# Query rows as three bf16 parts, bf16 transposed one-hots, and a gather ring of twenty steps in a graph-transformer layer

## The diff under test

The node phase writes each tile's query rows as three bf16 parts (ScalarE rounds, GpSimd subtracts) to a DRAM tensor, and while the step tables are built they are loaded into `slots`, whose rows grow from 260 to 384 fp32 words. The transposed one-hot is bf16, and each query product is three bf16 matmuls that accumulate in PSUM. The ring of gathered steps has 20 places in place of 24, that of weighted rows four in place of three, and the step rows are broadcast in halves of four steps. The loops of the edge phase hold five chunks in each turn in place of three.

```diff
 VH = HD + 1
 SLOT = H * VH
 ROW = D + SLOT
-RING = 3
+RING = 5
+KVR = 20
+WR = 4
+QP = 3
+PITCH = QP * D // 2
+QL = 10
...
+
+    def add_slots(self, ctx, nc):
+
+
+        self.slots = ctx.enter_context(nc.sbuf_tensor("slots", [P, NT + 1, PITCH], F32))
...
                 sp.dma_start(xt[:, g.b, :, :],
                              x[ds(g.i * (2 * P), 2 * P), :].rearrange("(t p) d -> p t d", p=P)).then_inc(s_x[g.b], 16)
+            def store_q(n, b):
+                sp.wait_ge(s_lo, n + 1)
+                sp.dma_start(q_d[ds(n * P, P), :], qp[:, b, :, :].rearrange("p a d -> p (a d)")).then_inc(s_qo[b], 16)
+
             def store_qm(n, b):
                 sp.wait_ge(s_qm, n + 1)
...
                 dve.wait_ge(s_g[0], n + 1)
-                dve.tensor_tensor(c.slots[:, ds(n + 1, 1), 0:D].rearrange("p a d -> p (a d)"),
-                                  pqk[0:P, 0:D], bias[:, 0, :], ALU.add)
+                wait(dve, s_rest, n - 1)
+                dve.tensor_tensor(qf[:, j, :], pqk[0:P, 0:D], bias[:, 0, :], ALU.add).then_inc(s_qf, 1)
                 wait(dve, s_kvo[j], 16 * g.i)
                 dve.tensor_tensor(kv[:, j, 0:D], pqk[0:P, D:2 * D], bias[:, 1, :], ALU.add).then_inc(s_qk, 1)
...
                 wait(pool, s_vs, n - 1)
                 pool.tensor_tensor(xnb[:, j, :], xn[:, g.b, j, :], bias[:, 3, :], ALU.add).then_inc(s_xnb, 1)
+            def q_rest(n, j):
+
+                pool.wait_ge(s_hi, n + 1)
+                wait(pool, s_lo, n - 1)
+                pool.tensor_tensor(qr[:, j, :], qf[:, j, :], qp[:, j, 0, :], ALU.subtract).then_inc(s_rest, 1)
+
+            def q_low(n, j):
+
+                pool.wait_ge(s_mid, n + 1)
+                pool.tensor_tensor(qp[:, j, 2, :], qr[:, j, :], qp[:, j, 1, :], ALU.subtract).then_inc(s_lo, 1)
+
...
                 with_bias(g, 1)
+                if g.within(1, NGR):
+                    q_low(2 * g.i - 1, 1)
+                q_rest(2 * g.i, 0)
                 if g.within(0, NGR - 1):
                     reciprocal_root(g.plus(1))
                 mixq(2 * g.i, 0, g.i)
                 if g.within(0, NGR - 1):
                     with_bias(g.plus(1), 0)
+                q_low(2 * g.i, 0)
+                q_rest(2 * g.i + 1, 1)
             reciprocal_root(Group(0, 0))
             pool.wait_ge(s_b, 64)
             with_bias(Group(0, 0), 0)
             group_bodies(pool, body)
             mixq(NT - 1, 1, NGR - 1)
+            q_low(NT - 1, 1)
         @block.scalar
         def _(act):
...
+            def q_high(g, n, j):
+
+                act.wait_ge(s_qf, n + 1)
+                if g.within(1, NGR):
+                    act.wait_ge(s_qo[j], 16 * g.i)
+                act.activation(qp[:, j, 0, :], qf[:, j, :], ACT.Copy).then_inc(s_hi, 1)
+
+            def q_middle(n, j):
+                act.wait_ge(s_rest, n + 1)
+                act.activation(qp[:, j, 1, :], qr[:, j, :], ACT.Copy).then_inc(s_mid, 1)
+
             def body(g):
                 for j in range(2):
                     n = 2 * g.i + j
                     if j == 0 or g.within(0, NGR - 1):
                         keep_turned(n + 1, 1 - j)
+                    if j or g.within(1, NGR):
...
-    def place(self, s):
-
-        return (self.off * SPC + s) % RING
+    def place(self, s, ring):
+
+        return (self.off * SPC + s) % ring
+
+    def lap(self, s, ring):
+
+        return RING * SPC // ring * self.i + (self.off * SPC + s) // ring
...
         body(Chunk(0, c))
-    turns = (NCH - 2 * RING) // RING
-    with eng.Fori(1, turns + 1) as i:
+    turns = NCH // RING - 1
+    with eng.Fori(1, turns) as i:
         for u in range(RING):
             body(Chunk(i, u))
-    for c in range(RING * (turns + 1), NCH + 2):
+    for c in range(RING * turns, NCH + 2):
+        body(Chunk(0, c))
+
+
+def chunk_turns(eng, body):
+
+
+    for c in range(RING):
+        body(Chunk(0, c))
+    with eng.Fori(1, NCH // RING - 1) as i:
+        for u in range(RING):
+            body(Chunk(i, u))
+    for c in range(NCH - RING, NCH):
         body(Chunk(0, c))
...
             sp.wait_ge(s_out, 16)
+        @block.scalar
+        def _(act):
+            q_rows = q_d.rearrange("(g t p) d -> g p t d", t=NT // QL, p=P)
+            for g in range(QL):
+                for lo, hi in ((0, 112), (112, P)):
+                    act.dma_start(c.slots[lo:hi, 1 + g * (NT // QL):1 + (g + 1) * (NT // QL), :].bitcast(BF16),
+                                  q_rows[g, lo:hi, :, :]).then_inc(s_q, 16)
+            act.wait_ge(s_q, 16 * 2 * QL)
+
         @block.vector
         def _(dve):
             cnt = Count(dve, s_v)
+            dve.memset(c.slots[:, 0, 0:SLOT], 0.0)
             dve.memset(ones[:, :], 1.0)
             dve.memset(raw[0:1, 2, 0, 0:1], -1).then_inc(s_set, 1)
             for a, fill in enumerate((N, 0, -1, -1)):
...
-        kv = sb("kv", [EP, RING, SPC, 2, ROW])
+        kv = sb("kv", [EP, KVR, 2, ROW])
         idx = sb("idx", [EP, RING, T], I32)
-        rb = sb("rb", [128, RING, SPC, EG], BF16)
+        rb = sb("rb", [128, 2, SPC // 2, EG], BF16)
         oh = sb("oh", [EP, OR, 2, P])
-        ohT = sb("ohT", [P, OR, 2, EP])
+        ohT = sb("ohT", [P, OR, 2, EP], BF16)
         prod = sb("prod", [EP, 2, D])
         score = sb("score", [EP, RING, H, T])
         masked = sb("masked", [EP, H, T])
...
         scale = sb("scale", [P, H])
-        wv = sb("wv", [EP, RING, 2, SLOT])
+        wv = sb("wv", [EP, WR, 2, SLOT])
         pq = [ps(f"pq{b}") for b in range(2)]
         pa = [ps(f"pa{b}") for b in range(2)]
...
-        s_gath = [[sem(f"rows_in{r}_{s}") for s in range(SPC // 2)] for r in range(RING)]
+        s_gath = [sem(f"rows_in{r}") for r in range(KVR // 2)]
...
+        s_rb = [sem(f"steprows_in{r}") for r in range(2)]
         block = ctx.enter_context(nc.Block())
         @block.sync
         def _(sp):
             def load_rows(k):
-
-                wait(sp, S["onehotT"], (k.c - RING + 1) * SPC)
-                sp.dma_start(rb[:, k.ring, :, :].rearrange("p s e -> p (s e)"),
-                             st.row_d[ds(k.c * SPC, SPC), :].rearrange("s e -> (s e)").partition_broadcast(128)
-                             ).then_inc(s_rb[k.ring], 16)
-
-            for r in range(RING):
-                load_rows(Chunk(0, r))
-            turns = (NCH - RING) // RING
-            with sp.Fori(1, turns + 1) as i:
-                for u in range(RING):
-                    load_rows(Chunk(i, u))
-            for k in range(RING * (turns + 1), NCH):
-                load_rows(Chunk(0, k))
+                for u in range(2):
+
+                    wait(sp, S["onehotT"], k.c * SPC - SPC // 2 + u * (SPC // 2))
+                    sp.dma_start(rb[:, u, :, :].rearrange("p s e -> p (s e)"),
+                                 st.row_d[ds(k.c * SPC + u * (SPC // 2), SPC // 2), :].rearrange("s e -> (s e)")
+                                 .partition_broadcast(128)).then_inc(s_rb[u], 16)
+
+            chunk_turns(sp, load_rows)
         @block.gpsimd
         def _(pool):
             def gather(k):
                 for s in range(SPC):
-
-                    wait(pool, S["weighted"], (k.c - RING) * SPC + s + 1)
+                    r = k.place(s, KVR)
+
+                    wait(pool, S["weighted"], k.c * SPC + s - KVR + 1)
                     if s == 0:
                         pool.wait_ge(S["idx_staged"], k.c + 1)
                     pool.sem_inc(S["gather_go"], 1)
                     for j in range(2):
                         pool.indirect_dma_start(
-                            out=kv[:, k.ring, s, j, :], out_offset=None, in_=kv_d[:, :],
+                            out=kv[:, r, j, :], out_offset=None, in_=kv_d[:, :],
                             in_offset=bass.IndirectOffsetOnAxis(ap=idx[:, k.ring, 2 * s + j:2 * s + j + 1], axis=0)
-                        ).then_inc(s_gath[k.ring][s // 2], 16)
-
-            for k in range(RING):
-                gather(Chunk(0, k))
-            turns = (NCH - RING) // RING
-            with pool.Fori(1, turns + 1) as i:
-                for u in range(RING):
-                    gather(Chunk(i, u))
-            for k in range(RING * (turns + 1), NCH):
-                gather(Chunk(0, k))
+                        ).then_inc(s_gath[r // 2], 16)
+
+            chunk_turns(pool, gather)
         @block.vector
         def _(dve):
...
             def onehotT(k, s):
-                dve.wait_ge(s_rb[k.ring], 16 * k.turn + 16)
+                dve.wait_ge(s_rb[s // (SPC // 2)], 16 * k.c + 16)
                 wait(dve, S["query_rows"], k.c * SPC + s - OR + 1)
-                dve.tensor_scalar(ohT[:, s % OR, :, :], rb[0:P, k.ring, s, :].rearrange("p (j e) -> p j e", j=2),
+                dve.tensor_scalar(ohT[:, s % OR, :, :], rb[0:P, s // (SPC // 2), s % (SPC // 2), :].rearrange("p (j e) -> p j e", j=2),
                                   c.lane[0:P, 0:1], None, ALU.is_equal).then_inc(S["onehotT"], 1)
             def stage_idx(k):
...
```

(51 more changed lines are left out.)

## The program it belongs to

```python
q = (x @ Wq + bq).reshape(n, H, D)          # n = 6250, H = 4, D = 64
k = (x @ Wk + bk).reshape(n, H, D)
v = (x @ Wv + bv).reshape(n, H, D)
qi = q[dst]
kj = k[src]
vj = v[src]
alpha = jnp.sum(qi * kj, axis=-1) / jnp.sqrt(jnp.float32(D))
m = jax.ops.segment_max(alpha, dst, num_segments=n)
ex = jnp.exp(alpha - m[dst])
denom = jax.ops.segment_sum(ex, dst, num_segments=n)
a = ex / (denom[dst] + 1e-16)
out = jax.ops.segment_sum(a[..., None] * vj, dst, num_segments=n)
```

## Baseline

| stretch of the span (us) | length | PE busy | DVE busy | ACT busy | POOL busy | PE clock | DMA share |
|---|---|---|---|---|---|---|---|
| 0 to 205 (node projections) | 205 | 184.57 | 115.97 | 39.68 | 53.60 | 1.00 | 0.33 |
| 410 to 480 (step tables, first gathers) | 70 | 42.78 | 32.66 | 0.31 | 20.62 | 0.72 | 0.35 |
| 480 to 1000 (edge steps) | 520 | 415.52 | 483.78 | 357.31 | 349.57 | 0.96 | 0.70 |
| 1000 to 1500 (edge steps) | 500 | 400.35 | 464.94 | 351.79 | 320.37 | 0.97 | 0.67 |
| whole span | 2730.2 | 2174.8 | 2083.8 | 1314.6 | 1421.7 | 0.94 | |

### Profiler output for the unedited kernel

One profiled execution on the slowest core, in us unless ns is written; L12 is line 12 of the kernel. 1 busy time (PEld: TensorE's weight loads), 2 busy tenths in 40 slices (PEclk: granted clock), 3 DMA queues, 4 the chain that ended last, 5 costly groups with the idle time before them and its releaser, 6 DMA issues. The chain is left out here.

```text
span 2730.2 us, 51332 instructions
## 1 busy us (share of the span) xinstructions
PE 2174.8 (80%) x9168; PEld 1496.5 (55%) x9169; DVE 2083.8 (76%) x6464; ACT 1314.6 (48%) x4776; POOL 1421.7 (52%) x1563
## 2 busy tenths in 40 slices
PE   7999956787887777877778778748999999388880
PEld 3555443555555555555555455527888887266660
DVE  4666534999999999999999999945888887444446
ACT  1222220577776677666777677753444443122220
POOL 2222202776666666666666666403777777244440
PEclk9999987899999999999999999979999999599995
DMA  3333303776666666666666666423221222233338
GB/s 103 104 102 104 96 24 101 236 231 195 192 195 200 198 193 191 195 197 201 194 191 194 205 199 200 137 85 110 70 76 58 75 70 63 62 96 97 100 84 288
DMA packets 196244, 390.09 MB, mean 143 GB/s; under 512 B 41501, under 2 KB 113453, under 8 KB 196065
## 3 DMA queue, kind: packets, MB, share of 16 engines
q0 software_dynamic: 97024, 259.51, 33.6%
q1 hardware_dynamic: 91026, 121.99, 14.2%
q10 hardware_dynamic: 8015, 6.92, 0.8%
HBM read 326.99 MB, written 61.11 MB: 142 GB/s over the span
## 5 line engine op out<-in xcount | busy, mean ns | idle before, releaser
L867 POOL DMA_INDIRECT e_kv<-kv_rows,e_idx x880 | 859.8, 977 | 499.9 <-ACT e_wv L1049 226.1
L1049 ACT ACTIVATE e_wv<-e_kv,e_ex 128x65 f32<-128x65 f32 x3520 | 871.7, 337 | 127.2 <-PE e_pa L1112 124.0
L1102 PE MATMUL e_pq<-slots,e_ohT 125*128 x1760 | 505.9, 412 | 64.1 <-DVE e_ohT L899 49.3
L1112 PE MATMUL e_pa<-e_wv,e_oh 128*125 128x260 f32 x1760 | 507.6, 412 | 14.2 <-ACT e_wv L1049 5.7
L1102 PEld LDWEIGHTS e_pq<-slots,e_ohT 125*128 125x128 f32 x1760 | 322.8, 198 | 213.6 <-issue 176.7
L911 DVE TENSOR_TENSOR e_prod<-e_pq,e_kv 128x512 f32<-128x512 f32 x440 | 297.7, 677 | 68.2 <-issue 49.3
L1112 PEld LDWEIGHTS e_pa<-e_wv,e_oh 128*125 128x125 f32 x1760 | 304.6, 193 | 78.8 <-ACT e_wv L1049 14.4
L917 DVE TENSOR_REDUCE e_score<-e_prod 128x8 f32<-128x512 f32 x440 | 297.3, 676 | 4.5 <-issue 1.0
L1811 POOL DMA_INDIRECT expert_rows<-m_y,m_dest x108 | 127.6, 1182 | 189.9 <-DVE m_y L1893 182.5
L932 DVE SCALAR_TENSOR_TENSOR slots<-slots,e_keep,e_pa 125x260 f32 x440 | 208.9, 475 | 15.6 <-PE e_pa L1112 9.2
L1665 PE MATMUL d_pffn<-d_W,d_fT 128*125 128x256 f32 x800 | 188.2, 384 | 0.0
(11 more groups left out here) (288 smaller groups left out, 3389.0 us busy)
## 6 DMA issues: line engine op xcount, KB each, us to landing
e_rb<-step_rows SPq DMA_DIRECT2D x55, 512.0 KB, 5.4
e_kv<-kv_rows,e_idx POOLq DMA_INDIRECT x880, 3.8
m_tk<-token_rows SPq DMA_DIRECT2D x108, 126.0 KB
kv_rows<-n_kv SPq DMA_DIRECT2D x50, 252.0 KB
f_ya<-expert_rows SPq DMA_DIRECT2D x25, 448.0 KB
n_xt<-in_x_dram SPq DMA_DIRECT2D x25, 250.0 KB
skip_rows<-n_s SPq DMA_DIRECT2D x50, 125.0 KB
mixq_rows<-n_qm SPq DMA_DIRECT2D x50, 125.0 KB
```

The costliest lines, as they stand in the source:

```text
L867: pool.indirect_dma_start(out=kv[:, k.ring, s, j, :], out_offset=None, in_=kv_d[:, :], in_offset=bass.IndirectOffsetOnAxis(ap=idx[:, k.rin ...
L1049: m = act.activation(w4[:, j, h, :], kv[:, k.ring, s, j, D + h * VH:D + (h + 1) * VH], ACT.Copy, scale=ex[:, k.ring, h, 2 * s + j:2 * s + ...
L1102: m = pe.matmul(pq[s % 2][0:EP, j * D:(j + 1) * D], ohT[:, s % OR, j, :], c.slots[:, ds(n + 1, 1), 0:D].rearrange("p a d -> p (a d)"), sta ...
L1112: m = pe.matmul(pa[s % 2][0:P, 0:SLOT], oh[:, s % OR, j, :], wv[:, k.place(s), j, :], start=j == 0, stop=j == 1)
```

## Timing with the edit

Slower: a run takes 1.3% more time than it did.

The changed kernel takes 2764.89 us (median of 4 runs, 2759.9 to 2765.74) against 2727.89 us before (median of 4 runs, 2725.12 to 2730.16): ratio 1.0132, 95% interval 1.0115 to 1.015. The change makes it 37 us slower; the profiled spans differ by 33.4 us (2763.6 and 2730.2).

A forecast was written before the change was run, and what follows sets the result against it. VectorE was taken to set the pace of 440 edge steps at some 3 us each. The terms -29 - 20 + 10 + 2 + 10 = -27 us gave about 2702 us, range 2655 to 2750.

The forecast's parts named there:

- priced at 12 us: Stages ahead of the edge steps: 2 us for extra node-stage work plus 10 us for loading the query parts.
- the node stage is TensorE's, so the extra ScalarE and GpSimd work there costs about 2 us: Node stage: TensorE sets the pace, so the added rounding and subtracting on other engines costs about 2 us.
- I add 10 us: Table stage: 9.6 MB of query parts load alongside the raw edge lists VectorE awaits, costing 10 us.
- The bf16 one-hot: Edge steps: bf16 output halves some 132 ns of VectorE's 364 ns transposed one-hot, saving 29 us over 440 steps.
- The loop turns: Edge loop: 9 turns in place of 16, seven fewer VectorE idle waits of about 2.9 us, saving some 20 us.
- The shorter gather ring: Edge steps: 20 places in place of 24 leave about 12 us from release to use, adding 10 us of stalls.
- TensorE's relief in the edge steps: Edge steps: three bf16 query products mostly relieve TensorE, which has room, so worth little by itself.
- The sum of the edge terms: Edge steps: one-hot -29, loop turns -20 and shorter gather ring +10 us.

## Looking back

### Why the prediction was wrong

The main cause: the way of the query rows through DRAM, as three bf16 parts, was priced at 12 us and cost 72.6 us ahead of the edge steps (48.7 in the node phase, 23.9 in the table stage), against a gain of 42.5 us in the edge steps. With just these two costs undone (four buffers for the parts, their stores split into 112 and 13 rows, their loads held until the edge lists had landed) and the bf16 one-hot, the rings and the DRAM tensor kept, the kernel took 2690.91 us, below both the 2764.89 us of the change and the 2727.89 us before. The forecast was 2702 us, within 2655 to 2750.

- **The step that failed first: "the node stage is TensorE's, so the extra ScalarE and GpSimd work there costs about 2 us".** The change cost 48.7 us there. The engines had the room: with four buffers for the parts and their stores split into 112 and 13 rows, the same ScalarE and GpSimd work left TensorE busy 230 of 230 us between 100 and 330 us. What lacked room was the DMA of copies of 125 rows. In that stretch no slice of 5.75 us moved more than 121 to 123 GB/s, before, after or with four buffers; with the split it was up to 144. At 122 GB/s, by estimate, a tile's 627 KB need 5.3 us of the 6.2 that TensorE took for a tile, and the 815 KB of the change 6.8 us. The DMA share told nothing of this: it stood at 0.32 before, which looks like a third of what there is, and at 0.33 after; only the split lifted it, to 0.45. The prediction never asked what the new 187.5 KB a tile would meet. The Trainium skill, page DMA: Bandwidth & Descriptors, section Why a DMA increments its semaphore by 16 and not by 1, states that a copy runs on the largest number of engines up to 16 that divides the outer dimension of both its sides. By it 125 rows run on 5 engines, an estimated share of 5/16 or 0.31. The trace is within 0.02 of that (0.32 and 0.33); it doesn't show the engines one by one.
- **A second cause in the same stage.** The parts had two buffers, and ScalarE, which must round a later tile's rows into one, waited for the store out of it: 113.1 us of waits between 100 and 330 us. ScalarE's lateness passed to GpSimd's `rstd`, to VectorE's normalising and to TensorE. Either cause alone was enough to hold the stage: with four buffers alone it ended at 429.7 us, with split stores alone at 422.9, with both at 394.9, and with neither at 443.5.
- **"I add 10 us" for the loads of the parts beside the edge lists: mis-sized.** The contention was foreseen, but it cost 23.9 us. The 9.6 MB were issued ahead of the lists, and VectorE's wait for these rose from 13.21 to 38.62 us. With the loads held until the lists had landed, the way to the first score was 67.4 us against 66.6 before and 90.5 with the change.
- **The bf16 one-hot, forecast at 29 us by halving an estimated 132 ns of its 364.** The operation fell to 302 ns, 62 x 440 = 27 us. Put alone into the kernel before, with three bf16 products for each query product, it took 297 ns, and the edge steps gained 21.6 us. The Trainium skill, page VectorE: DVE Perf Modes, sections Mode 2×_2P — use both read ports for one tensor and Mode 4×_2P — both tricks at once, states two elements a cycle for such an operation with fp32 and four with bf16. The trace agrees with a doubled rate: 62 and 67 ns saved where half of the 132 is 66.
- **The loop turns (five chunks in the body in place of three), forecast at 20 us.** VectorE's idle waits with no releaser went from 17 to 9 and from 49.3 to 28.8 us, 20.5 us less. Before, 15 of the 17 last 3 us or more and come every three chunks; of the nine left, eight do and come every five. So they are the loop's; no run changed the turns alone.
- **The shorter gather ring (20 steps in place of 24), forecast at 10 us of stalls.** VectorE waited 17.4 us for gathered rows, 15.1 before: about 2 us.
- **TensorE's relief in the edge steps was worth little, as forecast.** With the bf16 one-hot and three bf16 products put into the kernel before, TensorE's busy time between 480 and 1000 us fell from 415.5 to 371.1 us, yet the edge steps gained 21.6 us, no more than the 29 (67 x 440 ns) that the one-hot alone saves VectorE.

The sum of the edge terms, -29 - 20 + 10 = -39 us, came close to the measured -42.5, in part by luck: the one-hot brought about 7 us less than forecast and the ring cost 8 us less. The sign was lost in the two stages ahead.

### What to carry to other kernels

A DMA share well under 1 isn't room: here it stood at 0.32 to 0.33 while the bytes rose, and splitting 125 rows into 112 and 13 lifted it. Ask what shape of copy holds it there. When a value is sent on a detour through DRAM, follow it from buffer to store to reload: how many buffers cover the store's return, which engine waits in order for it, and what transfer at the other end is issued behind the reload. Price the stages that feed the change as carefully as the one it is meant for.

### What the runs showed that was not expected

With copies of 125 rows alone the DMA share read 0.32 to 0.33 between 100 and 330 us whether 102 GB/s were moved (before), 114 (after) or 119 (four buffers), so it didn't tell a stage with room from one without. The rate against its ceiling, 121 to 123 GB/s in the fastest slices of all three, did. With the query stores split and four buffers the same stretch moved 132 GB/s at a share of 0.49, TensorE again setting the pace. And two limits in one stage hid each other: removed singly they gave 13.8 and 20.6 us, together 48.6.
